# Least nodes and flag of a graph layer's front: transposes on TensorE and row maxima on VectorE in place of GpSimd's maxima over partitions, tiles normalized two ahead

## The chip, the cores and the metric

The kernel runs on one core of a Trainium2 chip. The metric is the device time of one execution in microseconds (us), lower is better. A core has five engines with instruction queues of their own: TensorE (PE: matmuls and transposes into PSUM; PEld is its weight load), VectorE (DVE), ScalarE (ACT), GpSimd (POOL) and SyncE (SP, which here only issues DMAs). They meet at semaphores.

## What is computed

A graph layer on x (6250 x 256) with 106250 edges (`src`, `dst`, sorted by `dst`). Cut to what matters:

```python
xn = _layernorm(x)                                            # (x - mean) / sqrt(var + 1e-5), per row
# graph branch: sum of xn[src] into dst, then dense layers and gates
agg = segment_sum(xn[src], dst, num_segments=6250)
h = relu(agg @ W_rel + b_rel + xn @ W_root)                   # then LSTM-like gates, @ W_fc
# linear attention branch
k = xn @ Wk + bk;  k_phi = where(k > 0, k + 1, exp(k))
kv, k_sum = einsum(k_phi, v), k_phi.sum(rows)                 # needs all rows before any query
x = x + gnn(xn) + mix(xn)
x = x + moe_ffn(layernorm(x))
```

## The kernel before

The kernel is a chain of blocks, with a barrier of all engines between them: `front_phase`, `mix_phase` (attention; it also gathers rows for edges), `rest_phase`, `gnn_phase`, routing and expert layers. The change touches the front alone.

**The front** runs over 49 tiles of 128 rows, in 7 batches of 7. For each tile t: VectorE normalizes it into `xnb` (`normalize`, L404); ScalarE casts it to float16 (`high`, L490) and GpSimd forms the rest of it (`low_ready`, L349), together the table from which edges gather later; TensorE transposes it into `psT` (L538), ScalarE copies that twice (`save_transposed`, L502 and L503, `xT_saved`), GpSimd forms the low part of the transposed tile (L355, `lowT_ready`); TensorE multiplies it with Wk (`keys`, L546); VectorE adds the bias (L412, the "key bias"); ScalarE makes exp and relu of it (L509, L510); VectorE combines them (`feature_map`, L418); TensorE adds to the moments (L555). The stages are skewed: in turn s of VectorE's loop stand `normalize(s)`, some statistics, `prepare_edges(s)`, `keys(s - 2)` and `feature_map(s - 3)`, in that order. Most buffers are double, so every engine can be at most some two tiles from the next.

**Statistics and scales.** Batch b of x (7 tiles) is loaded at once into `xin[b % 2]`. The statistics of batch b + 1 (`stats`, L387) are computed during the turns with s % 7 from 3 to 6 of batch b; `scales(b)`, a chain of small instructions each waiting for the last, comes ahead of the batch's first normalization.

**SyncE** walks over t in order. At the end of a batch it waits for `xn_ready` of its last tile, issues the load of batch b + 2, the store of xn, and after `low_ready` the store of the table. After every fourth tile it waits for `lowT_ready` and stores that chunk of `xs_stage`. Whatever stands behind a wait in this order is late with it.

**Least nodes.** Edges are cut into 208 groups of 512. A group's sums go into a window of 40 nodes that begins at its least `dst`. `lowest_nodes` (turn 1) forms, for each of 128 partitions and each group, the negated minimum `low` (128 x 208). The maximum over the partitions of it, for each group and in every partition, is `nbase`; GpSimd makes it with one `partition_all_reduce` in its iteration t == 2 (L359). `prepare_edges` uses it from turn 10 on. `anyout` (turn 19) says for each partition whether an edge lies outside its window; a second `partition_all_reduce` at t == 32 (L377) gives the flag, copied to `flag_i` in turn 40. GpSimd also clears `accT` (t == 8 and t == 16, L361 and L366) and splits weights (L369, L374). Its queue is in order, so tiles wait behind each of these.

Of the kernel before, what the change touches and what calls it, by code (L numbers as in the profile page):

```python
# [35 lines left out]
ALU = mybir.AluOpType  # L36
ACT = mybir.ActivationFunctionType
AX = mybir.AxisListType
RMAX = bass.bass_isa.ReduceOp.max

P = 128
N = 6250
# [16 lines left out]
NSG = -(-EDGES // SGE)  # L59
# [141 lines left out]
def front_phase(nc, io, sb, psum, sem, edges, accT, ident, src_t, dst_rel, base_i, flag_i, iota_w, wq, w1, colb,  # L201
                headm, wv, bv, wo, mom, xs, xs_in, state_in):

    T = FRONT_T
    TILES = NROW // P
    B = TILES // T
    C = 4
    CHUNKS = -(-TILES // C)

    LAST_CUTS = (TILES - 4, TILES - 2)  # L210
    assert B % 2

# [5 lines left out]
    with ExitStack() as ctx:  # L218
# [18 lines left out]
        low = sb(ctx, "low", [P, NSG])  # L237
# [6 lines left out]
        w_raw = edges.ring[:].rearrange("p r c d -> p (r c d)").bitcast(F32)  # L244
        w1_raw, wq_raw = w_raw[:, 0:K2 * FF], w_raw[:, K2 * FF:K2 * FF + K2 * D]
        anyout = sb(ctx, "anyout", [P, 1])
        anyall = sb(ctx, "anyall", [P, 1])
        psT = psum(ctx, "psT", [P, 2, 512])
        psK = psum(ctx, "psK", [P, 2, 512])
        psM = psum(ctx, "psM", [P, K2, 512])  # L250
# [12 lines left out]
        rest_out = sem(ctx, "rest_out")  # L263
        cleared = sem(ctx, "cleared")
        made = sem(ctx, "made")
        to_reduce = sem(ctx, "to_reduce")
        reduced = sem(ctx, "reduced")
        nstep = sem(ctx, "nstep")
        st_ready = sem(ctx, "st_ready")
        xn_ready = sem(ctx, "xn_ready")  # L270
# [65 lines left out]
        @block.gpsimd  # L336
        def _(pool):
            pool.memset(ident[:], 0.0).then_inc(cleared, 1)
            pool.wait_ge(cleared, 1)
            pool.affine_select(out=ident[:], in_=ident[:], compare_op=ALU.not_equal, fill=1.0,  # L340
                               base=0, pattern=[[-1, P]], channel_multiplier=1).then_inc(made, 1)
            pool.memset(xnb[:, :, :, D:D + 1], 1.0).then_inc(made, 1)
            pool.iota(iota_w[:], [[1, W]], base=0, channel_multiplier=0, allow_small_or_imprecise_dtypes=True)
            for t in range(TILES + 1):
                if t < TILES:
                    b, j = divmod(t, T)

                    pool.wait_ge(high_ready, t + 1)
                    pool.tensor_tensor(xhl[:, b % 2, j, 1, :], xnb[:, b % 2, j, 0:D], xhl[:, b % 2, j, 0, :], ALU.subtract  # L349
                                       ).then_inc(low_ready, 1)  # L350
                if t:
                    c, j = divmod(t - 1, C)
                    cut = slice(j * P, (j + 1) * P)
                    pool.wait_ge(xT_saved, t)
                    pool.tensor_tensor(xsb[:, c % 2, 1, :, cut], xTf[:, (t - 1) % 2, :, :], xsb[:, c % 2, 0, :, cut].bitcast(F32),  # L355
                                       ALU.subtract).then_inc(lowT_ready, 1)
                if t == 2:
                    pool.wait_ge(to_reduce, 1)
                    pool.partition_all_reduce(nbase[:], low[:], P, RMAX).then_inc(reduced, 1)  # L359
                elif t == 8:  # L360
                    pool.memset(accT[:, 0, :], 0.0)  # L361
                elif t == 13:
                    pool.wait_ge(xs_out[0], 16)
                    pool.dma_start(xs[:], io["xs_dram"][:, :, :, 0:GN].bitcast(F32R)).then_inc(xs_in, 16)
                elif t == 16:
                    pool.memset(accT[:, 1, :], 0.0)  # L366
                elif t == 22:
                    pool.wait_ge(raw_high, 1)
                    pool.tensor_tensor(wq[:, 1, :, :].rearrange("p k d -> p (k d)"), wq_raw,  # L369
                                       wq[:, 0, :, :].rearrange("p k d -> p (k d)").bitcast(F32), ALU.subtract)  # L370
                elif t in (24, 27):
                    k = (t - 24) // 3
                    pool.wait_ge(raw_high, 2)
                    pool.tensor_tensor(w1[:, 1, k, :], w1_raw[:, k * FF:(k + 1) * FF], w1[:, 0, k, :].bitcast(F32), ALU.subtract)  # L374
                elif t == 32:
                    pool.wait_ge(to_reduce, 2)
                    pool.partition_all_reduce(anyall[:], anyout[:], P, RMAX).then_inc(reduced, 1)  # L377

        @block.vector
        def _(dve):  # L380
            step = Chain(dve, nstep, 0, None)

            def stats(t):
                b, j = divmod(t, T)
                if j == 0:
                    dve.wait_ge(x_in[b % 2], 16 * (b // 2 + 1))
                nc.vector.bn_stats(st[:, j, :], xin[:, b % 2, j, :]).then_inc(st_ready, 1)  # L387

            def scales(b):
                dve.wait_ge(st_ready, (b + 1) * T)  # L390
                for j in range(T):
                    step.start(nc.vector.bn_aggr(mv[:, j, :], st[:, j, :]))
                step.wait()
                step(nc.vector.tensor_scalar(var[:], mv[:, :, 1], EPS, None, ALU.add))
                rsqrt_steps(nc, step, var[:], rstd[:], tmp[:])
# [25 lines left out]
            def lowest_nodes():  # L421

                dve.wait_ge(dst_in, 16)
                step(nc.vector.tensor_copy(dst_f[:], dst_t[:]))
                step(nc.vector.tensor_reduce(low[:], dst_f[:].rearrange("p (s c) -> p s c", c=CPS), AX.X, ALU.min))
                nc.vector.tensor_scalar(low[:], low[:], -1.0, None, ALU.mult).then_inc(to_reduce, 1)

            def prepare_edges(s):

                if s == 10:  # L430
                    dve.wait_ge(reduced, 1)
                    dve.wait_ge(edges_in, 16)
                    step(nc.vector.scalar_tensor_tensor(out=nbase[:], in0=closed[:], scalar=-1.0, in1=nbase[:],
                                                        op0=ALU.mult, op1=ALU.min))
                elif s == 11:
                    step.start(nc.vector.tensor_scalar(base_i[:], nbase[:], -1.0, None, ALU.mult))
                elif s == 12:
                    step(nc.vector.tensor_tensor(dst_rel[:].rearrange("p (s c) -> p s c", c=CPS),
                                                 dst_f[:].rearrange("p (s c) -> p s c", c=CPS),
                                                 nbase[:].rearrange("p (s o) -> p s o", o=1).to_broadcast([P, NSG, CPS]), ALU.add))  # L440
                elif s == 13:
                    step(nc.vector.tensor_scalar(outside[:], dst_rel[:], 0.0, None, ALU.is_lt))
                elif s == 17:
                    step(nc.vector.scalar_tensor_tensor(out=outside[:], in0=dst_rel[:], scalar=float(W), in1=outside[:],
                                                        op0=ALU.is_ge, op1=ALU.max))
                elif s == 18:
                    step(nc.vector.scalar_tensor_tensor(out=outside[:], in0=dst_f[:], scalar=float(N), in1=outside[:],
                                                        op0=ALU.is_lt, op1=ALU.mult))
                elif s == 19:
                    nc.vector.tensor_reduce(anyout[:], outside[:], AX.X, ALU.max).then_inc(to_reduce, 1)  # L450
                elif s == 20:
                    step(nc.vector.scalar_tensor_tensor(out=dst_rest[:], in0=dst_f[:], scalar=BIG, in1=outside[:],
                                                        op0=ALU.add, op1=ALU.mult))
                elif s == 24:
                    nc.vector.tensor_scalar(dst_rest[:], dst_rest[:], -BIG, None, ALU.add).then_inc(rest_ready, 1)
                elif s == 40:
                    dve.wait_ge(reduced, 2)
                    step(nc.vector.tensor_copy(flag_i[:], anyall[:]))

            for t in range(T):  # L460
                stats(t)
            dve.wait_ge(w_in[1], 16)
            for s in range(TILES + 3):
                if s < TILES:
                    if s % T == 0:
                        scales(s // T)
                    normalize(s)
                for j in ((), (), (), (0, 1), (2, 3), (4, 5), (6,))[s % T]:
                    t = (s // T + 1) * T + j
                    if t < TILES:  # L470
                        stats(t)
                if s == 1:
                    lowest_nodes()
                prepare_edges(s)
                if 2 <= s < TILES + 2:
                    keys(s - 2)
                if s >= 3:
                    feature_map(s - 3)
# [52 lines left out]
        def _(pe):  # L531
# [24 lines left out]
                                            start=(t == 0), stop=(t == TILES - 1))  # L556
                last.then_inc(acc_done, 1)

            pe.wait_ge(made, 2)
            pe.wait_ge(w_in[0], 16)  # L560
            for s in range(TILES + 4):
                if s < TILES:
                    transposes(s)
                if 1 <= s < TILES + 1:
                    keys(s - 1)
                if s >= 4:
                    moments(s - 4)
# [1492 lines left out]
```

## Time and profile before

| | us |
|---|---|
| median of 3 runs | 1855.66 (1853.18 to 1861.83) |
| the profiled execution | 1852.97 |
| its span | 1851.0 |
| the front in it | 0 to 178.75 |

The profile is of one execution. Busy times are of each engine; a bracket at the end of a row of the timeline gives the idle time ahead of the instruction and what ended it. "issue" is time in which the engine waited for nothing that the profile shows. A row may merge several instructions (xN). Two instructions of an engine in sequence overlap slightly, so a start is a better mark than an end.

### The profile page before, as it was taken

The page shows a single profiled execution, that of the slowest core. Times are in us where ns is not written, and L with a number is a line of the kernel's source. Part 1 is how long each engine was busy: PE and PEld are TensorE (multiplying, and loading weights), DVE is VectorE, ACT ScalarE, POOL GpSimd, SP SyncE. Part 2 cuts the span into 40 slices and gives each one's busy share as a digit, 9 for nine tenths or more (in the row PEclk, how much of TensorE's full clock was granted, in tenths as well). Part 3 has the DMA queues.
Part 4 walks back from the last instruction along what each step waited for, and adds up shares of the span by engine and source line. Part 5 has one row for each costly group of instructions (what it writes and reads, how often), then busy time and mean ns, then how long its engine had stood idle before and what let it go on. Part 6 is the DMA issues. An engine that isn't in the chain of part 4 may idle for free. (4 is left out here: it accounts for less than half of the span.)

```text
span 1851.0 us, 30388 instructions
## 1 busy us (share of the span) xinstructions
PE 1588.9 (86%) x10606; PEld 1318.3 (71%) x10606; DVE 1162.0 (63%) x2830; ACT 717.0 (39%) x1343; POOL 1111.1 (60%) x1088
## 2 busy tenths in 40 slices
PE   3668688888888888449999999999999975999996
PEld 2556477777677777437888888888888874888885
DVE  5866777777777777333444544444544354999998
ACT  3546444444444445233222232222232333444553
POOL 3655777666666666617777667766766002566663
PEclk8889899999999999769999999999999996999998
DMA  5566555444444443353554544544444102011111
GB/s 194 187 225 223 155 144 158 127 126 129 130 125 126 129 122 94 108 193 103 157 150 138 150 117 149 154 136 139 143 122 141 45 29 79 23 46 46 46 46 48
DMA packets 129810, 226.91 MB, mean 123 GB/s; under 512 B 16041, under 2 KB 93839, under 8 KB 129423
## 3 DMA queue, kind: packets, MB, share of 16 engines
q0 software_dynamic: 53664, 134.71, 25.2%
q1 hardware_dynamic: 76015, 90.49, 15.0%
q8 instruction: 77, 1.26, 0.3%
q14 instruction: 54, 0.44, 0.1%
HBM read 179.82 MB, written 45.32 MB: 122 GB/s over the span
## 5 line engine op out<-in xcount | busy, mean ns | idle before, releaser
L588 POOL DMA_INDIRECT ring<-table_dram,src_t x832 | 830.5, 998 | 359.9 <-issue 234.9
L1617 PE MATMUL psF<-h_split,w_ih 128*128 128x500 f32 (+1 forms) x1872 | 432.4, 385 | 2.0 <-DVE h_split L1493 2.0
L1617 PEld LDWEIGHTS psF<-h_split,w_ih 128*128 128x128 f32 x1872 | 336.1, 188 | 62.8 <-DVE h_split L1493 2.5
L1861 POOL TENSOR_TENSOR hg_split<-hg,hg_split 128x500 fp32r<-128x500 f32 (+1 forms) x104 | 146.1, 1414 | 117.5 <-ACT hg_split L1889 117.3
L614 PEld LDWEIGHTS psG<-oh,ring 128*128 128x128 f16 x3328 | 103.1, 97 | 156.7 <-issue 140.0
L614 PE MATMUL psG<-oh,ring 128*128 128x40 f16 x3328 | 120.4, 182 | 102.5 <-issue 45.3
L1137 PE MATMUL psF<-x_split,w 128*128 128x500 f32 (+1 forms) x624 | 186.8, 455 | 1.9 <-ACT ff_split L857 1.9
L1974 PE MATMUL psF<-z_split,e 128*128 128x500 f32 (+1 forms) x624 | 148.9, 385 | 16.7 <-DVE z_split L1904 16.7
L1137 PEld LDWEIGHTS psF<-x_split,w 128*128 128x128 f32 x624 | 135.1, 230 | 31.5 <-issue 7.7
L1152 PE MATMUL psN<-w,ff_split 128*125 128x256 f32 x1200 | 150.8, 283 | 2.5 <-DVE ff_split L1017 1.3
L1152 PEld LDWEIGHTS psN<-w,ff_split 128*125 128x125 f32 x1200 | 144.1, 186 | 2.8 <-DVE ff_split L1017 1.4
L1985 PE MATMUL psN<-e,hg_split 128*125 128x512 f32 x400 | 143.9, 397 | 1.3
L1974 PEld LDWEIGHTS psF<-z_split,e 128*128 128x128 f32 x624 | 111.8, 191 | 37.9 <-issue 16.8
L629 DVE TENSOR_TENSOR accT<-accT,psG 128x80 f32 x208 | 48.6, 234 | 115.6 <-PE psG L614 68.8
L856 ACT ACTIVATE ff_hidden<-psF,colb 128x500 f32<-128x500 f32 (+1 forms) x104 | 68.6, 659 | 113.8 <-PE psF L1137 102.1
L1987 PE MATMUL psN<-e,hg_split 128*125 128x256 f32 x400 | 111.9, 280 | 0.0
L1437 ACT ACTIVATE gi<-psF,gnn_cols 128x500 f32<-128x500 f32 (+1 forms) x52 | 34.5, 663 | 184.4 <-PE psF L1617 184.4
L1541 DVE TENSOR_TENSOR gi<-gi,gg 128x500 f32<-128x500 f32 (+1 forms) x52 | 34.3, 659 | 101.8 <-ACT gg L1437 101.8
L1888 ACT ACTIVATE hg<-psF,e1b 128x500 f32<-128x500 f32 (+1 forms) x104 | 69.0, 663 | 73.3 <-PE psF L1974 61.7
L1017 DVE TENSOR_TENSOR ff_split<-ff_hidden,ff_split 128x500 fp32r<-128x500 f32 (+1 forms) x104 | 67.4, 656 | 45.7 <-ACT ff_split L857 45.5
L1549 DVE TENSOR_TENSOR hl<-go,gi 128x500 f32<-128x500 f32 (+1 forms) x52 | 33.2, 659 | 98.8 <-ACT gi L1451 98.8
L1630 PE MATMUL psN<-w_fc,hl 128*125 128x256 f32 x400 | 92.1, 384 | 1.7 <-DVE hl L1549 1.7
(196 smaller groups left out, 2761.9 us busy)
## 6 DMA issues: line engine op xcount, KB each, us to landing
ring<-table_dram,src_t POOLq DMA_INDIRECT x832
xs_dram<-xs_stage SPq DMA_DIRECT2D x12, 1024.0 KB, 5.1
xs<-xs_dram POOLq DMA_DIRECT2D x12, 1000.0 KB, 5.9
g_xs<-xs_dram POOLq DMA_DIRECT2D x12, 1000.0 KB, 10.8
xin<-in_x SPq DMA_DIRECT2D x7, 896.0 KB, 7.6
xng<-xn_dram SPq DMA_DIRECT2D x12, 500.0 KB
s_dram<-rows_sum SPq DMA_DIRECT2D x12, 500.0 KB
s1g<-s_dram SPq DMA_DIRECT2D x12, 500.0 KB
```

The source lines that it names most:

```text
L588: pool.indirect_dma_start(out=self.ring[:, t % RING, c, :], out_offset=None, in_=self.table[:, :], in_offset=bass.IndirectOffsetOnAxis(ap= ...
L614: last = self.nc.tensor.matmul(psG[:, t % 2, k * W:(k + 1) * W], self.ring[:, t % RING, c, cut:cut + P], self.oh[:, t % OH, c, :], start=( ...
L856: nc.scalar.activation(fh[:, s % 2, 0:n], psF[:, pos % F, 0:n], ACT.Relu, bias=colb[:, B1 + s:B1 + s + 1])
L1137: last = nc.tensor.matmul(psF[:, pos % F, 0:n], w1[:, wp, k, s * P:(s + 1) * P], x1_s[:, xp, k, 0:n], start=(k == 0 and (wp, xp) == PARTS[0]),
L1152: last = nc.tensor.matmul(psN[0:SUB, p, s % 2, :], ff_s[:, fp, k, s * SUB:(s + 1) * SUB], w2[:, wp, k, :], start=(k == 0 and (fp, wp) == P ...
L1617: last = nc.tensor.matmul(psF[:, pos % F, 0:n], w_ih[:, wp, k, x * DH + m * P:x * DH + (m + 1) * P], h_s[:, xp, k, 0:n], start=(k == 0 and ...
L1630: last = nc.tensor.matmul(psN[0:SUB, s % 2, j, :], hl[:, k, cut:cut + SUB], w_fc[:, k, :], start=(k == 0), stop=(k == HM - 1))
L1861: pool.tensor_tensor(h_s[:, 1, m, 0:n], hx[:, m % 2, 0:n], h_s[:, 0, m, 0:n].bitcast(F32), ALU.subtract).then_inc(h_low, 1)
L1888: nc.scalar.activation(hx[:, m % 2, 0:n], psF[:, m % F, 0:n], ACT.Gelu, bias=bias)
L1974: last = nc.tensor.matmul(psF[:, m % F, 0:n], e1[:, wp, m // HM, k, (m % HM) * P:(m % HM + 1) * P], z_s[:, half, xp, k, 0:n], start=(k == ...
L1985: nc.tensor.matmul(psN[0:SUB, j, :], h_s[:, 0, m, j * SUB:(j + 1) * SUB], e2[:, m, :, :].rearrange("p t d -> p (t d)"), start=(m == 0), st ...
L1987: last = nc.tensor.matmul(psN[0:SUB, j, 0:D], h_s[:, 1, m, j * SUB:(j + 1) * SUB], e2[:, m, 0, :], start=False, stop=(m == TILES - 1))
```

## The change

The two `partition_all_reduce` calls leave GpSimd. In their place: in TensorE's turn 4 two transposes bring `low` into PSUM with groups on partitions (two halves of 104), in VectorE's turn 6 a maximum over the free axis gives `lowest` (104 x 2), in turn 7 two products with the identity put it on the diagonal of 104 x 104, in TensorE's turn 9 two matmuls with a matrix of ones (104 x 128) spread it over all partitions, and `prepare_edges` reads that in turn 10 from PSUM. For the flag: a transpose of `anyout` (TensorE, turn 30), a maximum over one row and the copy (VectorE, turn 34). Besides, VectorE's loop starts two turns earlier and normalizes tile s + 2 in turn s; scales and statistics move with it, the rest of the turn stays.

```diff
--- before.py
+++ after.py
@@ -36,7 +36,6 @@
 ALU = mybir.AluOpType
 ACT = mybir.ActivationFunctionType
 AX = mybir.AxisListType
-RMAX = bass.bass_isa.ReduceOp.max
 
 P = 128
 N = 6250
@@ -207,6 +206,8 @@
     C = 4
     CHUNKS = -(-TILES // C)
 
+    AHEAD = 2
+    HALF = NSG // 2
     LAST_CUTS = (TILES - 4, TILES - 2)
     assert B % 2
 
@@ -244,7 +245,11 @@
         w_raw = edges.ring[:].rearrange("p r c d -> p (r c d)").bitcast(F32)
         w1_raw, wq_raw = w_raw[:, 0:K2 * FF], w_raw[:, K2 * FF:K2 * FF + K2 * D]
         anyout = sb(ctx, "anyout", [P, 1])
-        anyall = sb(ctx, "anyall", [P, 1])
+        anyall = sb(ctx, "anyall", [1, 1])
+        lowest = sb(ctx, "lowest", [NSG // 2, 2])
+        diag = sb(ctx, "diag", [NSG // 2, 2, NSG // 2])
+        ones = sb(ctx, "front_ones", [NSG // 2, P])
+        psE = psum(ctx, "psE", [P, 2, 512])
         psT = psum(ctx, "psT", [P, 2, 512])
         psK = psum(ctx, "psK", [P, 2, 512])
         psM = psum(ctx, "psM", [P, K2, 512])
@@ -263,8 +268,12 @@
         rest_out = sem(ctx, "rest_out")
         cleared = sem(ctx, "cleared")
         made = sem(ctx, "made")
-        to_reduce = sem(ctx, "to_reduce")
-        reduced = sem(ctx, "reduced")
+        low_ready_all = sem(ctx, "lowest_ready")
+        low_t = sem(ctx, "lowest_t")
+        diag_ready = sem(ctx, "diag_ready")
+        nbase_ps = sem(ctx, "nbase_ps")
+        any_ready = sem(ctx, "any_ready")
+        any_t = sem(ctx, "any_t")
         nstep = sem(ctx, "nstep")
         st_ready = sem(ctx, "st_ready")
         xn_ready = sem(ctx, "xn_ready")
@@ -340,6 +349,7 @@
             pool.affine_select(out=ident[:], in_=ident[:], compare_op=ALU.not_equal, fill=1.0,
                                base=0, pattern=[[-1, P]], channel_multiplier=1).then_inc(made, 1)
             pool.memset(xnb[:, :, :, D:D + 1], 1.0).then_inc(made, 1)
+            pool.memset(ones[:], 1.0).then_inc(made, 1)
             pool.iota(iota_w[:], [[1, W]], base=0, channel_multiplier=0, allow_small_or_imprecise_dtypes=True)
             for t in range(TILES + 1):
                 if t < TILES:
@@ -354,10 +364,7 @@
                     pool.wait_ge(xT_saved, t)
                     pool.tensor_tensor(xsb[:, c % 2, 1, :, cut], xTf[:, (t - 1) % 2, :, :], xsb[:, c % 2, 0, :, cut].bitcast(F32),
                                        ALU.subtract).then_inc(lowT_ready, 1)
-                if t == 2:
-                    pool.wait_ge(to_reduce, 1)
-                    pool.partition_all_reduce(nbase[:], low[:], P, RMAX).then_inc(reduced, 1)
-                elif t == 8:
+                if t == 8:
                     pool.memset(accT[:, 0, :], 0.0)
                 elif t == 13:
                     pool.wait_ge(xs_out[0], 16)
@@ -372,9 +379,6 @@
                     k = (t - 24) // 3
                     pool.wait_ge(raw_high, 2)
                     pool.tensor_tensor(w1[:, 1, k, :], w1_raw[:, k * FF:(k + 1) * FF], w1[:, 0, k, :].bitcast(F32), ALU.subtract)
-                elif t == 32:
-                    pool.wait_ge(to_reduce, 2)
-                    pool.partition_all_reduce(anyall[:], anyout[:], P, RMAX).then_inc(reduced, 1)
 
         @block.vector
         def _(dve):
@@ -423,14 +427,21 @@
                 dve.wait_ge(dst_in, 16)
                 step(nc.vector.tensor_copy(dst_f[:], dst_t[:]))
                 step(nc.vector.tensor_reduce(low[:], dst_f[:].rearrange("p (s c) -> p s c", c=CPS), AX.X, ALU.min))
-                nc.vector.tensor_scalar(low[:], low[:], -1.0, None, ALU.mult).then_inc(to_reduce, 1)
+                nc.vector.tensor_scalar(low[:], low[:], -1.0, None, ALU.mult).then_inc(low_ready_all, 1)
 
             def prepare_edges(s):
 
-                if s == 10:
-                    dve.wait_ge(reduced, 1)
+                if s == 6:
+                    dve.wait_ge(low_t, 1)
+                    step(nc.vector.tensor_reduce(lowest[:], psE[0:HALF, 0, 0:2 * P].rearrange("p (c n) -> p c n", c=2), AX.X, ALU.max))
+                elif s == 7:
+                    for c in range(2):
+                        nc.vector.tensor_scalar(diag[:, c, :], ident[0:HALF, 0:HALF], lowest[:, c:c + 1], None, ALU.mult
+                                                ).then_inc(diag_ready, 1)
+                elif s == 10:
+                    dve.wait_ge(nbase_ps, 1)
                     dve.wait_ge(edges_in, 16)
-                    step(nc.vector.scalar_tensor_tensor(out=nbase[:], in0=closed[:], scalar=-1.0, in1=nbase[:],
+                    step(nc.vector.scalar_tensor_tensor(out=nbase[:], in0=closed[:], scalar=-1.0, in1=psE[:, 1, 0:NSG],
                                                         op0=ALU.mult, op1=ALU.min))
                 elif s == 11:
                     step.start(nc.vector.tensor_scalar(base_i[:], nbase[:], -1.0, None, ALU.mult))
@@ -447,28 +458,30 @@
                     step(nc.vector.scalar_tensor_tensor(out=outside[:], in0=dst_f[:], scalar=float(N), in1=outside[:],
                                                         op0=ALU.is_lt, op1=ALU.mult))
                 elif s == 19:
-                    nc.vector.tensor_reduce(anyout[:], outside[:], AX.X, ALU.max).then_inc(to_reduce, 1)
+                    nc.vector.tensor_reduce(anyout[:], outside[:], AX.X, ALU.max).then_inc(any_ready, 1)
                 elif s == 20:
                     step(nc.vector.scalar_tensor_tensor(out=dst_rest[:], in0=dst_f[:], scalar=BIG, in1=outside[:],
                                                         op0=ALU.add, op1=ALU.mult))
                 elif s == 24:
                     nc.vector.tensor_scalar(dst_rest[:], dst_rest[:], -BIG, None, ALU.add).then_inc(rest_ready, 1)
-                elif s == 40:
-                    dve.wait_ge(reduced, 2)
-                    step(nc.vector.tensor_copy(flag_i[:], anyall[:]))
+                elif s == 34:
+                    dve.wait_ge(any_t, 1)
+                    step(nc.vector.tensor_reduce(anyall[:], psE[0:1, 0, 0:P], AX.X, ALU.max))
+                    step(nc.vector.tensor_copy(flag_i[0:1, :], anyall[:]))
 
             for t in range(T):
                 stats(t)
             dve.wait_ge(w_in[1], 16)
-            for s in range(TILES + 3):
-                if s < TILES:
-                    if s % T == 0:
-                        scales(s // T)
-                    normalize(s)
-                for j in ((), (), (), (0, 1), (2, 3), (4, 5), (6,))[s % T]:
-                    t = (s // T + 1) * T + j
-                    if t < TILES:
-                        stats(t)
+            for s in range(-AHEAD, TILES + 3):
+                n = s + AHEAD
+                if n < TILES:
+                    if n % T == 0:
+                        scales(n // T)
+                    normalize(n)
+                    for j in ((), (), (), (0, 1), (2, 3), (4, 5), (6,))[n % T]:
+                        t = (n // T + 1) * T + j
+                        if t < TILES:
+                            stats(t)
                 if s == 1:
                     lowest_nodes()
                 prepare_edges(s)
@@ -556,9 +569,22 @@
                                             start=(t == 0), stop=(t == TILES - 1))
                 last.then_inc(acc_done, 1)
 
-            pe.wait_ge(made, 2)
+            pe.wait_ge(made, 3)
             pe.wait_ge(w_in[0], 16)
             for s in range(TILES + 4):
+                if s == 4:
+                    pe.wait_ge(low_ready_all, 1)
+                    for c in range(2):
+                        last = nc.tensor.transpose(psE[0:HALF, 0, c * P:(c + 1) * P], low[:, c * HALF:(c + 1) * HALF], ident[:])
+                    last.then_inc(low_t, 1)
+                elif s == 9:
+                    pe.wait_ge(diag_ready, 2)
+                    for c in range(2):
+                        last = nc.tensor.matmul(psE[:, 1, c * HALF:(c + 1) * HALF], ones[:], diag[:, c, :], start=True, stop=True)
+                    last.then_inc(nbase_ps, 1)
+                elif s == 30:
+                    pe.wait_ge(any_ready, 1)
+                    nc.tensor.transpose(psE[0:1, 0, 0:P], anyout[:], ident[:]).then_inc(any_t, 1)
                 if s < TILES:
                     transposes(s)
                 if 1 <= s < TILES + 1:
```

## Rows read from the trace of the kernel before

**Rows 1.** The page, part 1: busy us of each engine, share, instructions.

```profile
PE 1588.9 (86%) x10606; PEld 1318.3 (71%) x10606; DVE 1162.0 (63%) x2830; ACT 717.0 (39%) x1343; POOL 1111.1 (60%) x1088
```

**Rows 2.** Busy time by window, the front: us; PE, PEld, DVE, ACT, POOL; clock, DMA.

```profile
0.00:178.75 178.75, 113.58 (x490) 89.63 (x490) 125.34 (x343) 83.33 (x250) 93.66 (x114) 0.89 0.61 207
```

**Rows 3.** Timeline at the barrier: start us, us, engine, line, operation.

```profile
178.75 0.33 SPq L770 DMA_DIRECT2D rows<-in_mix_rows  x1
...
179.49 1.19 POOL L588 DMA_INDIRECT ring<-table_dram,src_t  x1 [7.36 <-POOLq L218]
```

**Rows 4.** Timeline around the first reduction.

```profile
23.13 0.95 POOL L359 PARTITION_ALL_REDUCE nbase<-low  x1 [5.71 <-issue]
31.26 0.66 POOL L349 TENSOR_TENSOR xhl<-xnb,xhl 128x256 f16<-128x256 f32 x1 [7.18 <-issue]
...
32.71 0.37 ACT L502 COPY xT_full<-psT 128x256 f32<-128x256 f32 x1 [13.42 <-POOL xs_stage L355]
...
34.01 0.42 DVE L418 SCALAR_TENSOR_TENSOR kphi<-ek,rk 128x256 f32<-128x256 f32 x1 [12.91 <-ACT rk L510]
```

**Rows 5.** Timeline around the second reduction.

```profile
129.33 0.42 POOL L377 PARTITION_ALL_REDUCE anyall<-anyout  x1 [5.88 <-issue]
...
136.79 0.66 POOL L349 TENSOR_TENSOR xhl<-xnb,xhl 128x256 f16<-128x256 f32 x1 [7.04 <-issue]
...
139.60 0.43 DVE L418 SCALAR_TENSOR_TENSOR kphi<-ek,rk 128x256 f32<-128x256 f32 x1 [9.55 <-ACT rk L510]
```

**Rows 6.** Waits of VectorE in the front: us in total, times, longest.

```profile
DVE kphi L418 <- ACT rk L510: 23.0, 3, 12.9
DVE kphi L418 <- PE psM L555: 11.4, 16, 1.4
DVE st L387 <- DMA xin<-in_x: 6.2, 1, 6.2
DVE kb L412 <- PE psK L546: 4.9, 9, 1.1
```

**Rows 7.** Busy time by window, between and behind the stalls; columns as in rows 2.

```profile
34.40:129.30 94.90, 69.90 (x297) 55.07 (x295) 81.52 (x221) 49.17 (x148) 60.46 (x62) 0.90 0.67 220
...
140.00:157.30 17.30, 15.01 (x67) 11.65 (x65) 14.47 (x46) 10.95 (x34) 10.44 (x14) 0.93 0.50 177
157.30:176.00 18.70, 18.21 (x90) 15.31 (x90) 13.32 (x26) 12.83 (x39) 11.48 (x15) 1.00 0.86 297
```

**Rows 8.** VectorE's groups in the front: busy us, mean ns, idle before.

```profile
L404 DVE TENSOR_SCALAR xnb<-xin,mv,rstd 128x256 f32<-128x256 f32 x49 | 39.9, 816 | 0.3
...
L418 DVE SCALAR_TENSOR_TENSOR kphi<-ek,rk 128x256 f32<-128x256 f32 x46 | 25.8, 561 | 33.3 <-ACT rk L510 23.0 <-PE psM L555 9.9
...
L412 DVE TENSOR_TENSOR kb<-psK,bk 128x256 f32<-128x256 f32 x47 | 19.5, 414 | 4.9 <-PE psK L546 4.3
```

**Rows 9.** Timeline: first instruction of a scales chain, and what follows it.

```profile
126.28 0.57 DVE L392 BATCH_NORM_AGGREGATE mv<-st 128x2 f32<-128x6 f32 x7
...
129.30 0.41 DVE L404 TENSOR_SCALAR xnb<-xin,mv,rstd 128x256 f32<-128x256 f32 x1
```

**Rows 10.** Timeline: a normalization beside GpSimd's first memset.

```profile
43.90 6.09 DVE L404 TENSOR_SCALAR xnb<-xin,mv,rstd 128x256 f32<-128x256 f32 x1
...
44.51 5.33 POOL L361 MEMSET accT<- 128x6290 f32 x1
```

**Rows 11.** Timeline: key biases of tiles 9 and 17, loads 3 and 4; landing of all.

```profile
55.50 0.42 DVE L412 TENSOR_TENSOR kb<-psK,bk 128x256 f32<-128x256 f32 x1
...
60.70 0.63 SPq L288 DMA_DIRECT2D xin<-in_x  x1
...
82.14 0.41 DVE L412 TENSOR_TENSOR kb<-psK,bk 128x256 f32<-128x256 f32 x1
...
86.45 0.63 SPq L288 DMA_DIRECT2D xin<-in_x  x1
...
DMA to landing us min/median/max: 5.4/7.6/7.9
```

## The prediction

> **What bounds the kernel now.** I read the page's engine line first [rows 1]: TensorE is busy 86% of the span, GpSimd 60%. That says little of the change, which lies in the front, so next came the busy times of the front alone [rows 2]: in its 178.75 us VectorE is busy 125.3, TensorE 113.6, GpSimd 93.7. No engine fills the stage. What ends it is a barrier: the second phase begins at 178.75, and its first gather at 179.49, after GpSimd had stood idle for 7.36 us [rows 3]. Nothing of the later phases runs earlier, so a microsecond taken from the front is a microsecond of the span, unless a later phase loses it again; no row speaks for that.
>
> Then the timeline at the two reductions. The first [rows 4]: the reduction itself is 0.95 us long, but GpSimd idles 5.71 us before it and 7.18 us after it, for nothing that the profile shows ("issue"). ScalarE waits 13.42 us for GpSimd's low part (`lowT_ready`), and so VectorE waits 12.91 us for ScalarE. The second [rows 5]: 5.88 us, 0.42 us, 7.04 us, and VectorE waits 9.55 us. The same gaps stand around both, so they belong to this operation and not to a first use. Together they cost VectorE 12.9 + 9.55 = 22.5 us.
>
> Last VectorE's waits in the front [rows 6]: 23.0 us behind ScalarE (nearly all the two stalls), 11.4 and 4.9 behind TensorE, and 6.2 on x only at the very start: no later x load is late today. Between the stalls VectorE is busy 81.52 of 94.90 us and 14.47 of 17.30 [rows 7]: it is close to being the bound there. In the second of these stretches it handles seven tiles, 2.07 us each. In the last batch, which computes no statistics, TensorE sets the pace: 18.21 of 18.70 us for 90 matmuls, ten a tile, so 2.0 us a tile at the full clock.
>
> **Part 1: both reductions leave GpSimd.** Gain 12.9 + 9.55 = 22.5 us of VectorE's time. What VectorE did during the stalls was nothing, so all of it returns. The Trainium skill (GPSIMD Engine Reference, section 4, "When to use GPSIMD") names GpSimd as the engine for a reduction over partitions, which speaks against this change. The two reductions' busy times are 0.95 + 0.42 = 1.4 us [rows 4, 5]; by the page's rule and these alone nothing would be gained, and the rows differ from it by the gaps around them.
>
> **Part 2: what takes their place.** VectorE gets a maximum over 104x256 from PSUM (turn 6), two 104x104 products (turn 7), a maximum over 1x128 and a 1-element copy (turn 34); `nbase` reads PSUM instead of SBUF. The nearest row is the 128x256 addition from PSUM, 0.41 us [rows 8]. The first maximum costs that, the other three at most that, and the copy was there. Lower bound 0.9, upper 1.6; I take 1.3 us, all on VectorE, the busiest engine. TensorE gets five small instructions; at the mean of 18.21 / 90 = 0.2 us [rows 7] they are some 1.0 us, in turns where it waits for VectorE anyway, so nothing (if TensorE were the bound, that 1.0 us). Their waits look harmless: the transposes of turn 4 wait for `low`, made in VectorE's turn 1, the products of turn 9 for turn 7, the flag of turn 30 for turn 19, and VectorE reads each result one or more turns after TensorE issued it. The memset of `ones` is over before x lands. The `low` preparation stays.
>
> **Part 3: normalizing two ahead.** TensorE's transposes and ScalarE's cast of a tile now find it ready, also while VectorE computes the 3.0 us of `scales` (126.28 to 129.30 [rows 9]), seven times. VectorE's idle time outside the stalls is 13.4 + 2.8 = 16.2 us [rows 7]; some 2 us of that (an estimate) are the short gaps between the dependent steps of `scales` and stay. So at most 14 us are to be had, at least perhaps 4, since TensorE needs 2.0 us a tile itself and the two engines are nearly level. I take 10. The last batch keeps TensorE's pace: nothing.
>
> Not gained: GpSimd's two memsets of `accT`. A normalization that meets the first takes 6.09 us beside a memset of 5.33 [rows 10]; it is VectorE itself that stands, so tiles normalized ahead don't help it. The Trainium skill (SBUF — State Buffer, section "SBUF: two separate sides") has the pair of ports that VectorE and GpSimd share as an exclusive lock, which agrees with the 6.09 us. If TensorE were the bound, two tiles ahead would cover up to 4 us of each; I leave that out.
>
> **Part 4: the x loads come late.** This is the price of part 3. The statistics move two turns forward with the normalizations, but the load they need does not. Sync issues load b+2 only after the store of the chunk of four before it, and that waits for GpSimd's low part, which hangs on ScalarE and through it on VectorE's key bias of an earlier turn. Today load 4 is issued 4.3 us after the start of the key bias of tile 17 (82.14 to 86.45), load 3 5.2 us after that of tile 9 (55.50 to 60.70), and a load lands after 7.6 us [rows 11]. The pipeline from key bias to load stays, so x of batch 4 lands 4.3 + 7.6 = 11.9 us after that key bias. VectorE's way from there to the first statistics of batch 4 was five turns with `scales` in them and becomes, with `scales` earlier: feature map 0.56, turn 20 (0.82 + 0.41 + 0.56 = 1.8, and 1.0 for `dst_rest`), turn 21 1.8, a normalization 0.8: 6.0 us (durations [rows 8]). A wait of 5.9 us. For load 3: lands at 12.8; VectorE needs 0.56 + turn 12 (1.8, `scales` 3.0, `dst_rel` 1.0) + turn 13 2.4 + turn 14 1.8 + 0.8 = 11.3: a wait of 1.5. For loads 2 and 6 the same count gives 12.9 and 12.5 against 11.9 to 12.8: about nothing. Load 5 waits only for tile 27, four turns and a `scales` before its use. Sum 7.4; bounds 0 (if the low parts come earlier) and 13 (5.9 + 1.5, and 2.8 for each of two more that just miss). I take 7.5 us. Here the wait is new, behind it stand all normalizations and key biases, and everybody waits for those.
>
> **Sum.** 22.5 + 10 − 1.3 − 7.5 = 23.7 us. The profiled execution took 1852.97 us around a span of 1851.0; it becomes 1829.3. It lies at the fast end of the three runs shown (1853.18 to 1861.83, median 1855.66); from the median it is 1832. The front then ends near 155.
>
> **Rivals.**
> 1. The loads are in time. For it: they land in 5.4 us at best, and GpSimd and ScalarE run freer without stalls. Against: 5.9 us is a lot to make up. 23.7 + 7.5 = 31.2 us, 1824.5.
> 2. Normalizing ahead brings nothing, as VectorE and GpSimd block each other at any order. 22.5 − 1.3 − 7.5 = 13.7 us, 1842. Against: 16.3 us of waits behind TensorE [rows 6].
> 3. The change does not do what it says: the gap around a reduction is a swap that the gathers must then pay once. One gap of 7 us back: 1839. Against: the gathers start 0.74 us after the barrier though a reduction and a swap back lie before them [rows 3].
> 4. Slower. Each of the five later loads is late. The rest of the sum is 31.2 us, so it takes over 6.2 us each; at the full landing time of 7.6 us each it is 38 us: 1862. Against: it needs even the loads with 12 us of cover to miss entirely.
>
> **How the numbers follow.** Forecast 0.56, rival 1 0.20, rival 2 0.13, rival 3 0.06, rival 4 0.04, other 0.01. Predicted 1832. The range takes the bounds: best 22.5 + 14 − 1 − 0 = 35.5 us, 1820; worst 22.5 + 4 − 1.6 − 13 = 12 us, 1844; rivals 1 to 3 fall in it, rival 4 not. No change, within 0.5% (9.3 us, about what a measurement of this kernel can tell), needs rival 2 with both other terms at their worst: 0.07. Faster 0.89, slower 0.04.
>
> **What the profile after would show.** First gather near 156; no "issue" idle of GpSimd over 1 us before the tiles' low parts; VectorE's busy time in the front about 126.5, its waits for TensorE down from 16.3 to some 6; a wait on x of about 6 us after tile 24's normalization and one below 3 after tile 17's; the memset's 5 to 6 us still on a normalization; granted clock of the front above 0.89. I would be wrong if the waits on x are absent or at every batch, if ScalarE waits for chunk stores in the quicker front, or if the second phase is longer than before.

## The result, and the profile after

The changed kernel took 1835.95 us (median of 4 runs, 1833.69 to 1838.01) against 1856.58 for the kernel before beside it: a ratio of 0.9886, 95% interval 0.986 to 0.9913, some 20 us. The profiled execution took 1835.84 us around a span of 1834.0, 17.0 us less than the span before; the profiled execution of before had been one of its faster ones, which explains most of the distance between 17 and 20.

Busy times by window, of the kernel after, cut at the end of its front and 521.3 us further on, a cut by length and not the end of a phase (columns as in [rows 2]):

```profile
0.00:161.31 161.31, 114.34 (x497) 93.95 (x497) 132.26 (x347) 81.11 (x250) 91.54 (x113) 0.89 0.68 230
161.31:682.60 521.29, 438.00 (x3358) 363.43 (x3359) 379.97 (x918) 240.41 (x431) 356.44 (x351) 0.91 0.46 134
682.60:1834.00 1151.40, 1040.43 (x6761) 867.20 (x6759) 656.66 (x1569) 392.60 (x662) 660.93 (x624) 0.95 0.35 104
```

The front went from 178.75 [rows 2] to 161.31 us, 17.4 us less, and what follows it takes the same 1672.7 us (1672.25 before). The front ends at the barrier, and the first gather starts 0.72 us after it (0.74 before [rows 3]):

```profile
161.31 0.33 SPq L796 DMA_DIRECT2D rows<-in_mix_rows  x1
...
162.03 1.06 POOL L614 DMA_INDIRECT ring<-table_dram,src_t  x1 [7.46 <-POOLq L219]
```

So the whole change happened in the front, and less of it than the 23.7 us forecast. VectorE's idle time there fell from 178.75 - 125.34 = 53.4 to 161.31 - 132.26 = 29.0 us, its busy time rose by 6.9. VectorE's waits in the front after (as in [rows 6]):

```profile
DVE st L391 <- DMA xin<-in_x: 13.0, 2, 6.9
DVE kphi L422 <- PE psM L568: 7.4, 12, 1.4
...
DVE kb L416 <- PE psK L559: 1.4, 5, 0.4
```

The waits of 23.0 us behind ScalarE are gone, those behind TensorE fell from 16.3 to 8.8, and one new wait on x of 6.9 us stands beside the 6.2 us at the start. The timeline around it (as in [rows 11]):

```profile
77.24 0.42 DVE L416 TENSOR_TENSOR kb<-psK,bk 128x256 f32<-128x256 f32 x1
...
81.24 1.74 SPq L297 DMA_DIRECT2D xin<-in_x  x1
...
81.71 0.82 DVE L408 TENSOR_SCALAR xnb<-xin,mv,rstd 128x256 f32<-128x256 f32 x1
89.44 0.75 DVE L391 BATCH_NORM_STATS2 st<-xin 128x6 f32<-128x256 f32 x2 [6.92 <-DMA xin<-in_x]
```

This is load 4: issued 4.0 us after the key bias of tile 17, landed some 8 us later, and VectorE was through with tile 24's normalization by 82.5.

VectorE's normalizations, the groups that grew and the new ones (columns as in [rows 8]), and its two meetings with the memsets (timeline, as in [rows 10]):

```profile
L408 DVE TENSOR_SCALAR xnb<-xin,mv,rstd 128x256 f32<-128x256 f32 x49 | 40.1, 823 | 0.3
L422 DVE SCALAR_TENSOR_TENSOR kphi<-ek,rk 128x256 f32<-128x256 f32 x49 | 29.6, 603 | 7.6 <-PE psM L568 7.4
...
L114 DVE TENSOR_SCALAR rstd<-tmp 128x7 int32<-128x7 int32 x7 | 2.6, 376 | 0.2
L398 DVE TENSOR_SCALAR var<-mv 128x7 f32<-128x7 f32 x7 | 2.3, 335 | 0.2
...
L439 DVE TENSOR_SCALAR diag<-ident,lowest 104x104 f32<-104x104 f32 x2 | 1.4, 718 | 0.0
...
L436 DVE TENSOR_REDUCE lowest<-psE 104x2 f32<-104x256 f32 x1 | 0.4, 418 | 0.0
...
L469 DVE TENSOR_REDUCE anyall<-psE 1x1 f32<-1x128 f32 x1 | 0.3, 273 | 0.0
```

```profile
34.44 5.22 DVE L408 TENSOR_SCALAR xnb<-xin,mv,rstd 128x256 f32<-128x256 f32 x1
...
60.63 6.09 DVE L408 TENSOR_SCALAR xnb<-xin,mv,rstd 128x256 f32<-128x256 f32 x1
```

The two lines of `scales` (L398 and L114, 7 instructions each) had a mean of 171 ns before; longer ones among them, beside GpSimd's instructions, make the new means. Here is the head of one such chain, with GpSimd's rows between (timeline):

```profile
45.39 0.72 POOL L365 TENSOR_TENSOR xs_stage<-xT_full,xs_stage 128x256 fp32r<-128x256 f32 x1
45.42 0.72 DVE L398 TENSOR_SCALAR var<-mv 128x7 f32<-128x7 f32 x1
...
46.08 0.66 POOL L359 TENSOR_TENSOR xhl<-xnb,xhl 128x256 f16<-128x256 f32 x1
46.18 0.59 DVE L113 TENSOR_SCALAR tmp<-var 128x7 int32<-128x7 int32 x1
...
46.71 0.72 POOL L365 TENSOR_TENSOR xs_stage<-xT_full,xs_stage 128x256 fp32r<-128x256 f32 x1
46.81 0.65 DVE L114 TENSOR_SCALAR rstd<-tmp 128x7 int32<-128x7 int32 x1
47.49 0.17 DVE L120 SCALAR_TENSOR_TENSOR tmp<-rstd 128x7 f32<-128x7 f32 x1
```

The three instructions that run beside GpSimd's take 0.59 to 0.72 us; the one at 47.49, with GpSimd idle, takes 0.17, as do the eight after it.

### The profile page after: what moved, and what is told of

Same layout as the page of the kernel before. It is cut to its first block and busy times, and to the rows that moved or that the text cites. A ratio compares the mean times of both kernels' runs of the same rounds, so it can differ in the third digit from the quotient of the medians.

```text
span 1834.0 us, 30397 instructions
## 1 busy us (share of the span) xinstructions
PE 1592.8 (87%) x10613; PEld 1324.6 (72%) x10613; DVE 1168.9 (64%) x2834; ACT 714.1 (39%) x1343; POOL 1108.9 (60%) x1087
```

## The experiments

Ratios are to the kernel before on the same chip in the same series; its medians were 1855.92 us beside e1 to e4, 1851.89 beside e5 to e8, 1854.17 beside e9 to e11. The last column gives VectorE's waits in the front, on x and behind TensorE, in us. The front is read from each profile.

| run | us | ratio (95%) | front | VectorE busy in it | waits: x / TensorE |
|---|---|---|---|---|---|
| before | 1856.58 | | 178.75 | 125.3 | 6.2 / 16.3 |
| after | 1835.95 | 0.9886 (0.986 to 0.9913) | 161.31 | 132.3 | 13.0 / 8.8 |
| e1, reductions only | 1833.86 | 0.9872 (0.9853 to 0.9892) | 160.63 | 133.7 | 6.1 / 13.2 |
| e2, lead only | 1855.42 | 0.999 (0.9978 to 1.0002) | 181.34 | 126.9 | 15.0 / 13.0 |
| e3, loads 3 and 4 early | 1826.4 | 0.9831 (0.981 to 0.9851) | 156.41 | 132.6 | 6.2 / 10.2 |
| e4, lead of one | 1828.26 | 0.9842 (0.9822 to 0.9862) | 154.05 | 131.5 | 6.2 / 9.1 |
| e5, flag on GpSimd | 1845.45 | 0.9955 (0.9939 to 0.9971) | 171.51 | 129.7 | 15.7 / 7.7 |
| e6, e4 + first memset early | 1822.96 | 0.9841 (0.9828 to 0.9855) | 148.28 | 127.5 | 6.1 / 7.3 |
| e7, e4 + memsets in pieces | 1825.16 | 0.9853 (0.9838 to 0.9868) | 149.45 | 124.3 | 6.2 / 11.4 |
| e8, e4 + both early | 1823.58 | 0.9843 (0.983 to 0.9856) | 146.49 | 124.2 | 6.1 / 8.6 |
| e9, e4 again | 1827.99 | 0.985 (0.983 to 0.987) | 153.56 | 130.7 | 6.9 / 8.3 |
| e10, e4 + early + pieces | 1820.04 | 0.9819 (0.9801 to 0.9838) | 148.47 | 122.9 | 6.2 / 11.9 |
| e11, e3 + early + pieces | 1821.87 | 0.9831 (0.9814 to 0.9847) | 144.99 | 125.7 | 6.6 / 5.6 |

**e1, the reductions alone.**

```diff
-    AHEAD = 2
+    AHEAD = 0
```

> The changed kernel with the lead set to 0 tiles: both reductions on TensorE and VectorE, tiles normalized as before. Theory A (VectorE's own work sets the front; the lead trades 7.5 us of its waits behind TensorE for 6.9 us of waiting on x and some 5 us of longer VectorE instructions beside a busier GpSimd): 22.5 us of stalls gone less 2.1 us of new work, so about 1836, as fast as the changed kernel or up to 4 us faster; no wait on x behind the first. Theory B (the lead is worth some 3 us net, as forecast): 1856.6 - 22.5 + 1.3 = 1835, and slower than the changed kernel by about 3 us once that is where the forecast had it, so 1838 to 1839. The tell is the sign against the changed kernel and VectorE's busy time in the front: about 127.5 by A, 132 by B.

Measured 1833.86 us, the front 160.63 against 161.31 of the changed kernel: the reductions carry all of the gain, and the lead of two adds nothing to it. That is the number of theory A, but its tell fell: VectorE is busy 133.7 us with no lead at all, so its longer instructions are not the lead's doing. Against before, the front is 18.1 us shorter: 23.0 us of stalls are gone, VectorE is busy 8.3 us longer and waits 3.1 us less behind TensorE. Its windows and waits:

```profile
0.00:160.63 160.63, 112.36 (x497) 88.45 (x497) 133.65 (x347) 84.86 (x250) 94.88 (x113) 0.94 0.68 231
...
DVE kphi L422 <- PE psM L568: 9.5, 14, 1.4
DVE st L391 <- DMA xin<-in_x: 6.1, 1, 6.1
DVE kb L416 <- PE psK L559: 3.7, 6, 0.8
```

**e2, the lead alone.** The loop of the changed kernel in the kernel before, with its reductions on GpSimd.

```diff
-            for s in range(TILES + 3):
+            for s in range(-AHEAD, TILES + 3):
...
```

> The kernel before with only the loop of VectorE normalizing two tiles ahead; both reductions stay on GpSimd. Theory A: -7.5 us of waits behind TensorE, +6.9 us on x, +5 us of longer VectorE instructions: 1860 to 1861, slower than before. Theory B (forecast): -10 + 7.5: 1854. Both: the two stalls of VectorE beside the reductions stay, but shorter by the tiles that are ahead if the lead is a true buffer (then 2 to 4 us less each).

No difference that can be measured (0.999), the front of the one profile 2.6 us longer. VectorE's stalls beside the reductions fell from 23.0 to 19.5 us and its waits behind TensorE by 3.3, while 8.8 us of waiting on x were added. The two stalls shrank by less than 2 us each, where a true buffer was to save 2 to 4. Neither theory's number was met: the time lies between them, nearer to B's 1854.

**e3, the loads first.**

```diff
...
+                    for n in EARLY:                      # (1, 2)
+                        if t < n * T + T - 1 < t + C:
+                            sp.wait_ge(xn_ready, n * T + T)
+                            load(n + 2)
                     sp.wait_ge(lowT_ready, t + 1)
...
```

> The changed kernel, where SyncE issues x loads 3 and 4 ahead of the chunk's wait for the low parts and of its store. Theory A: the wait of 6.9 us on x goes, nothing takes its place: 1829. Rival: the DMA queues are the limit and the load or the chunk store lands later by as much, or VectorE then waits for TensorE: 1834 to 1836, with the wait renamed.

1826.4 us, below the 1829 expected, and the front 4.9 us shorter than after. The wait on x is gone but for the start's, and 1.4 us of it came back as waits behind TensorE:

```profile
DVE kphi L427 <- PE psM L573: 8.1, 11, 1.4
DVE st L396 <- DMA xin<-in_x: 6.2, 1, 6.2
DVE kb L421 <- PE psK L564: 2.1, 8, 0.4
```

So the load was late because of its place in SyncE's order, not for want of DMA bandwidth.

**e4, a lead of one, and e9, the same again.**

```diff
-    AHEAD = 2
+    AHEAD = 1
```

> The changed kernel with a lead of one tile in place of two. Theory A: the statistics that wait for load 4 come one turn later, so the wait on x falls by a turn, 1.8 to 2 us, to about 5; waits behind TensorE in between (8.8 to 16.3); 1833 to 1836. Theory B (each tile of lead helps): 1837 to 1838.

Better than both theories, 1828.26 us, with no wait on x. My count of a turn had missed where `scales` falls. Its timeline, VectorE and SyncE:

```profile
71.35 0.41 DVE L416 TENSOR_TENSOR kb<-psK,bk 128x256 f32<-128x256 f32 x1
...
72.13 0.57 DVE L396 BATCH_NORM_AGGREGATE mv<-st 128x2 f32<-128x6 f32 x7
...
74.82 0.63 SPq L297 DMA_DIRECT2D xin<-in_x  x1
...
83.59 0.74 DVE L391 BATCH_NORM_STATS2 st<-xin 128x6 f32<-128x256 f32 x2
```

With a lead of one the 4 us of `scales(3)` stand between the key bias of tile 17 (71.35) and the statistics (83.59) and cover the load; with a lead of two they come before the key bias. The second tile of lead crosses that boundary. Against e1 the first tile is worth 6.6 us of the front: 4.1 us less waiting behind TensorE, and VectorE busy 2.1 us less.

> The kernel with a lead of one once more, unchanged, on one chip beside the two below. Its first profile had a front of 154.05 us, as short as its VectorE work says, but a last phase of 1154.0 us where the others had 1149.6 to 1151.9. If that was this execution's own: front 154, last phase near 1151, and 24 to 25 us under the kernel before. If it belongs to the kernel: 1154 again.

The front was 153.56 us. The "last phase" of the expectations is what follows 521.25 us after the front's end; it took 1153.59 us, 2 to 3 us longer than in most profiles, as in e4. By what was expected that is the kernel's own; but both profiled executions were the slowest of their five, 2 to 3 us above the median (1831.14 against 1828.26, 1830.19 against 1827.99), so it can as well be theirs. e6 and e10, with the same lead, have 1151.4 and 1151.3, and e11, with a lead of two, 1153.6. What takes the time, and whose it is, stays open.

**e5, one reduction back.**

```diff
...
+                elif t == 32:
+                    pool.wait_ge(any_ready, 1)
+                    pool.partition_all_reduce(allp[:], anyout[:], P, RMAX).then_inc(any_t, 1)
...
```

> The changed kernel with only the flag's maximum back on GpSimd (at t == 32, as before). If the gaps around a partition_all_reduce are the price of each call: one pair of gaps of 6 and 7 us comes back and VectorE stands 8 to 10 us, so 1844 to 1846. If they were the price of the first call or of the place in the pipeline: 0 to 2 us, so 1836 to 1838, or both pairs at once, 1850 and more. The new maximum over one row goes (0.3 us).

The front is 10.2 us longer than after, and both gaps stand around the one call (timeline):

```profile
123.51 0.38 POOL L386 PARTITION_ALL_REDUCE allp<-anyout  x1 [5.67 <-issue]
130.96 0.66 POOL L361 TENSOR_TENSOR xhl<-xnb,xhl 128x256 f16<-128x256 f32 x1 [7.07 <-issue]
...
133.76 0.43 DVE L427 SCALAR_TENSOR_TENSOR kphi<-ek,rk 128x256 f32<-128x256 f32 x1 [10.85 <-ACT rk L527]
```

The time is the 1844 to 1846 expected if each call has its price, and so are the gaps. Not all of the 10.2 us is the stall: VectorE stands 11.4 us behind ScalarE and 2.7 us longer on x, waits 1.1 us less behind TensorE and is busy 2.6 us less. With both calls gone the gathers pay no gap either: what follows the front takes as long after as before (1672.7 and 1672.25 us), and the gathers begin 0.72 us after the barrier. That refutes rival 3.

**e6 to e8, the memsets of `accT`,** all on the lead of one: e6 moves the first to GpSimd's start, e7 cuts both into seven pieces, one a tile, e8 moves both.

(Lines cut, comments added; e8 has a second such line for `accT[:, 1, :]`.)

```diff
+            pool.memset(accT[:, 0, :], 0.0)                                  # e6, e8
...
-                    pool.memset(accT[:, 0, :], 0.0)
+                    pool.memset(accT[:, h, i * 899:min((i + 1) * 899, ACC)], 0.0)    # e7
```

> The kernel with a lead of one, its first memset of accT (t == 8) moved to GpSimd's start, where it stands idle for 10 us before x is normalized. If VectorE really stands still beside a memset and is the bound: the normalization of 5.2 us becomes one of 0.4 to 0.8, so 4.5 us less, 1823.7. Rival: VectorE finds TensorE or the x load not ready in the time won (its waits rise from 9.1 us), and 1826 to 1828 remains.

> The kernel with a lead of one, both memsets cut into seven pieces of 899 columns, one a tile. If VectorE stands beside whatever instruction of GpSimd is under way, a piece of some 0.8 us can hold it only for part of that, while its reads of PSUM and its statistics go on: of the 10 us lost 4 to 6 come back, so 1822 to 1824. Rival: the same columns block VectorE for the same time in sum: 1828.

> The kernel with a lead of one, both memsets at GpSimd's start. They end near 12.6 us and meet the scales of batch 0 (from 9.3), which then stand some 3.3 us, in place of two normalizations held for 10.4 us in sum: 7 us less, 1821, and 2 to 3 us less than with one of them moved. Rival: the late start of everything costs the 3.3 us twice (GpSimd's queue is late too), no better than with one moved, 1824.

The fronts answer clearly: 5.8, 4.6 and 7.6 us shorter than e4's, with VectorE's busy time 4.0, 7.2 and 7.3 us less; in e7 part of that turned into waits behind TensorE. e8 shows the price expected for the second memset, 3.22 us of one small instruction that begins beside it:

```profile
7.02 5.33 POOL L355 MEMSET accT<- 128x6290 f32 x1
9.16 3.22 DVE L396 TENSOR_SCALAR var<-mv 128x7 f32<-128x7 f32 x1
```

The small instruction ends at 12.38, the memset at 12.35. The Trainium skill (SBUF — State Buffer, "SBUF: two separate sides") has the pair of ports that VectorE and GpSimd share as an exclusive lock, held for a whole instruction; the two ends agree.

The times don't separate the three (0.9841, 0.9853, 0.9843), nor any of them from e4's 0.9842 in another series; in their own series the kernel before was itself 4 us faster (1851.89 against 1855.92). So what the memsets cost is shown in the front alone.

**e10 and e11, together.** The first memset at the start and the second in pieces, on e4 and on e3.

> Lead of one; first memset at GpSimd's start, second in seven pieces. If the two gains of VectorE's time add up: front 154.0 - 5.8 (first moved) - 2.3 to 4 (second cut) = 144 to 146 us, 8 to 10 us faster than the lead of one alone. Rival: TensorE becomes the bound (its own 2.0 us a tile, 98 us in sum, and a start at 12): VectorE's waits behind it rise from 7.3 to over 12 us, and the front stays at 147 to 148.

> Lead of two with loads 3 and 4 issued early, and the memsets as in the run above. If a second tile of lead has nothing to cover once nothing stalls: 146 to 148 us, no better than with one tile. If it covers more of VectorE's waits behind TensorE: 143 to 144.

The gains did not add in e10: VectorE's busy time fell to 122.9, its waits behind TensorE rose to 11.9, and the front stayed at 148.47, close to the rival's numbers. In e11 the second tile of lead then does help, front 144.99, though not in time: what follows the front took 1674.8 us against 1672.5. The front and the waits of e10, then of e11:

```profile
0.00:148.47 148.47, 114.16 (x497) 92.38 (x497) 122.94 (x347) 80.96 (x250) 93.44 (x119) 0.92 0.74 250
...
DVE kphi L422 <- PE psM L568: 9.8, 14, 1.4
...
DVE kb L416 <- PE psK L559: 2.1, 8, 0.4
```

```profile
0.00:144.99 144.99, 105.93 (x497) 88.23 (x497) 125.72 (x347) 81.30 (x250) 91.84 (x119) 0.98 0.76 256
...
DVE kphi L427 <- PE psM L573: 4.5, 9, 0.9
```

Both beat the changed kernel; which of them is faster in time can't be told (0.9819 and 0.9831, intervals overlap).

## Why the prediction came out as it did

**Part 1, the stalls, 22.5 us: right as to the stalls.** The 23.0 us behind ScalarE are gone in the profile after, the gaps of GpSimd too, and e5 puts 10.2 us of front back for one of the two. Rival 3 fell. That all of this time returns was not right: parts 1 and 2 alone, e1, took 18.1 us off the front where 22.5 - 1.3 = 21.2 were forecast.

**Part 2, the new work, 1.3 us: too small.** The first maximum took the 0.42 us of its nearest row, the flag's 0.27, but the two products 0.72 each: 2.1 in sum. They ran while GpSimd's instructions were under way. In e1 the products took 0.27 each and the sum was 1.2 us, so the size was right for instructions that nothing holds.

**Part 3, the lead, 10 us: too large.** Waits behind TensorE fell by 7.5 us, to 8.8 and not to some 6. The lead by itself, e1 against after, took 4.4 us of them. Parts 3 and 4 together were to bring 10 - 7.5 = 2.5 us; the front is 0.7 us longer with the lead than without it.

**Part 4, the late x load, 7.5 us: right in mechanism and nearly in size.** One wait of 6.9 us after tile 24's normalization, forecast 5.9; that after tile 17's, forecast 1.5, did not come. 6.9 against 7.4 in sum. e3 removed it by the order of SyncE alone, and rivals 1 and 4 fell.

**What the sum lacked: VectorE's busy time.** It rose by 6.9 us where 1.3 were forecast, which is most of the 6.3 us by which the front fell short (23.7 - 17.4). Over the new 2.1 us, `scales` gave 3.6, the feature maps 2.3 and the second memset 2.4 (a normalization of 3.72 us became one of 6.09), and the other normalizations took 2.2 back. (Instructions in sequence overlap, so these don't add up to 6.9 exactly.) I had taken durations from the front before as they stood, though they depend on what GpSimd does at the moment. The traces bear this out. Compare each VectorE instruction of the front with the shortest of the same operation, tile and shape that runs beside nothing of GpSimd's: those that run beside one of GpSimd's are longer by 30.1 us in sum before and by 36.5 after, those that run beside none by 1.0 and 0.9. e1 shows that the growth needs no lead, and it goes with the calls: VectorE is busy 125.3 and 126.9 us with two of them on GpSimd (before, e2), 129.7 with one (e5), 130.7 to 133.7 with none and the memsets in place (after, e1, e3, e4, e9). e6 to e8 show by experiment, for the memsets, that it is time held by GpSimd; for `scales` and the feature maps only the rows show it. Which instruction pays differs from run to run (in e1 the normalizations, 45.2 us where before had 39.9), and the rows did not tell it ahead.

**The memsets.** That the lead would not help them was right (5.22 and 6.09 us after), and I left them at that; e6 and e8 show that 6 to 8 us of the front, with a lead of one, lay there.

**The clock.** Forecast above 0.89 for the front, measured 0.89, as before. TensorE still stood in the memsets and in the wait on x. In e11, with the memsets out of the loop or in pieces and only 0.4 us of such a wait, the mean granted clock is 0.98 and TensorE is busy 105.9 us where it was 114.3 for the same work. But e10, with the memsets so too and no such wait, has 0.92 and 114.2 us, so taking them away is not enough; what makes the difference between the two is not shown.

**The end.** Front forecast to end near 155, measured 161.3; 1832 forecast, 1835.95 measured. The number is better than its parts, and some of that is luck: by the medians 20.6 us were gained, nearer to the forecast's 23.7; by the profiles 17.0, nearer to rival 2's 13.7. Rival 2, the lead brings nothing, said 1842 and held the late load as fixed. Its half is true in another way: e1 without any lead is as fast as the changed kernel, because the lead's gain in waits (4.4 us, and 1.4 of busy time) and the late load (6.9) cancel.

## What to carry to other kernels

When a loop is shifted so that its consumer asks earlier, follow each input back to what issues its load: here one load stood behind a store that waited for a slower engine, and took back what the shift had won. Count what lies between that issue and the use, and watch at which lead a large block such as `scales` moves from one side to the other. Busy time of an engine that another can hold is not its own: here, as the stalls went, it grew by 4.8 us beyond the new work, so leave a term for it, and try to move what can be done in an idle stretch out of the loop.

## What the runs showed of the hardware

A maximum over partitions on GpSimd of 128x208 or of 128x1 is busy 0.95 or 0.4 us, but the engine stands 5.7 to 5.9 us before it and 7.0 to 7.2 us after it, at each of the three calls traced (two before, one in e5) and at both sizes. Both results through TensorE and VectorE cost VectorE 1.2 us in all (e1), or 2.1 where GpSimd held two of the instructions (after). A memset of 128x6290 on GpSimd (5.33 us) holds a VectorE instruction of 128x7 elements for 3.22 us (e8) and one of 128x256 for up to 6.09 (after).

Of TensorE, two lines of the timeline after:

```profile
90.67 1.62 PE L559 MATMUL psK<-wk,xT_full 128*128 128x256 f32 x3 [6.68 <-DVE kb L416]
...
152.46 1.03 PE L559 MATMUL psK<-wk,xT_full 128*128 128x256 f32 x4
```

And the busy times around them, with the granted clock (columns as in [rows 2]):

```profile
89.40:92.30 2.90, 1.63 (x4) 1.39 (x5) 2.86 (x9) 1.66 (x6) 0.65 (x2) 0.50 1.09 387
150.00:156.00 6.00, 6.00 (x32) 5.22 (x31) 3.32 (x7) 4.15 (x14) 3.77 (x5) 1.00 0.96 326
```

After a stand of 6.7 us three matmuls take 1.62 us, 0.54 each, at a granted clock of 0.50, which is 1.2 GHz; of the same shape in a busy stretch four take 1.03, 0.26 each, at 1.00, which is 2.4 GHz. So these three cost some 0.8 us more than they would at the full clock (an estimate, 1.62 - 3 x 0.26), on top of the stall itself.
